# Attention with unscaled probabilities: o multiplied by turned inverses on its way out, and layer 1's weights split on ScalarE and VectorE

### Which function is being tuned?

```python
def _layer(x, wqkv, qs, ksc, wo, lg, lb, w1, b1, w2, b2):
    h = shift_token(x)
    q, k, v = jnp.split(h @ wqkv, 3, axis=-1)          # then split into heads
    q = l2norm(q) * qs
    k = l2norm(k) * ksc
    q, k = rotary_xpos(q, k)
    o = local_attention(q, k, v)     # own and preceding window, causal mask
    x = x + o @ wo
    h = layernorm(shift_token(x)) * lg + lb
    a, g = jnp.split(h @ w1 + b1, 2, axis=-1)
    return x + (a * gelu(g)) @ w2 + b2

# in local_attention
    sim = jnp.where(mask, -jnp.finfo(sim.dtype).max, sim)
    attn = jax.nn.softmax(sim, axis=-1)
    out = jnp.einsum('bhwij,bhwjd->bhwid', attn, bv)
```

### What was edited?

- The four scalings of a beat's probabilities are gone; the probabilities are turned as exp left them.
- `inverses` writes `rinv` for 64 columns of each head and window: one reciprocal with an input that is broadcast, 128x256 in place of 128x4.
- For every 2 beats TensorE turns four 128x128 blocks of `rinv` (`turn_inverses`), ScalarE copies them to `rT`, and VectorE multiplies the bank of o by `rT` into `o_rows` (`scale_result`).
- `oT` is split from `o_rows`, not from PSUM: for the first three banks on GpSimd, for the last on ScalarE and VectorE.
- The split of layer 1's weights in turns 1 to 6 leaves GpSimd (three passes); ScalarE writes the high half behind beat 8's copy, VectorE the low half in two parts around the last bank of o.
- `rn_ready` becomes a third step of `nrm_ready`; `rT` and `o_rows` lie over `sq` and `rs`, `rinv` over `on`.

```diff
--- before.py
+++ after.py
@@ -1188,7 +1188,7 @@
     vv = [sb(f"vv{t}", [P, INNER]) for t in range(NQ)]
     qkT = [sb(f"qkT{w}", [P, HC, C2]) for w in range(2)]
     pr = [[sb(f"pr{g}_{q}", [P, SC]) for q in range(3)] for g in range(2)]
-    mx = sb("mx", [P, BEATS, 2, 2]); rsum = sb("rsum", [P, BEATS, 2, 2]); rinv = sb("rinv", [P, BEATS, 2, 2])
+    mx = sb("mx", [P, BEATS, 2, 2]); rsum = sb("rsum", [P, BEATS, 2, 2])
     on = sb("on", [P, NQ, INNER])
 
     gg = [on[:, q, :] for q in range(2)]
@@ -1204,6 +1204,11 @@
     hh_raws = [sb(f"hh_raw{q}", [P, C2]) for q in range(2)]
     hh = [[hh_hi_all[:, (c + 1) % FK, :] for c in range(FK)], [hh_lo_all[:, c, :] for c in range(FK)],
           [hh_raws[c % 2][:, :] for c in range(FK)]]
+
+    rinv = over("rinv", "on", [P, 4, WINS, 2, DH])
+    rT = [over(f"rT{q}", f"sq{q}", [P, C2]) for q in range(2)]
+    o_rows = [over(f"o_rows{q}", f"rs{q}", [P, C2]) for q in range(2)]
+    RT_BANK, RT_BEATS = 7, (4, 5, 7, 9)
 
     raw_qkv = [over(f"raw_qkv{k}", f"qkT{k}", [P, 3 * INNER]) for k in range(KD)]
     raw_wo = over("raw_wo", "hh_hi", [P, HC, D], skip=2 * C2)
...
@@ -1281,6 +1287,16 @@
     w2_rows = ((slice(0, P), slice(0, FK - 1)), (slice(0, KSZ[-1]), slice(FK - 1, FK)))
 
     blk = ctx.enter_context(nc.Block())
+
+    def next_parts(n):
+
+        st = lambda k, size: stage[:, 0:size].rearrange("p (k n) -> p k n", k=k)
+        if n < 6:
+            whole = [h[:, n - 1, :] for h in wqkv[1]] if n < 3 else [flat(h[:, :, :]) for h in wo[1]] if n == 3 else [h[:, n - 4, :] for h in w1[1]]
+            size = 3 * INNER if n < 3 else HC * D if n == 3 else W1_COLS
+            return 16 * (n if n < 4 else 3 + len(W1_PARTS) * (n - 3)), [(whole[0], whole[1], stage[:, 0:size])]
+        raw = st(FK, FK * D)
+        return 16 * (3 + 2 * len(W1_PARTS) + 4), [tuple(flat(a[rows, c, :]) for a in (*w2[1], raw)) for rows, c in w2_rows]
 
     @blk.sync
     def _(sp):
@@ -1351,29 +1367,6 @@
         pool.memset(hh[0][FK - 1], W_SCALE).then_inc(cst_ready, 1)
         pool.memset(hh[1][FK - 1], 0.0).then_inc(cst_ready, 1)
 
-        def next_weights(n):
-
-            st = lambda k, size: stage[:, 0:size].rearrange("p (k n) -> p k n", k=k)
-            one = slice(0, 1)
-            if n in (1, 2):
-                pool.wait_ge(stage_in, 16 * n)
-                hi, lo = (a[:, n - 1, :] for a in wqkv[1])
-                split_on_pool(nc.gpsimd, hi, lo, stage[:, :], next_ready, 3 * n - 3)
-            elif n == 3:
-                pool.wait_ge(stage_in, 16 * 3)
-                hi, lo = (flat(a[:, :, :]) for a in wo[1])
-                split_on_pool(nc.gpsimd, hi, lo, stage[:, 0:HC * D], next_ready, 6)
-            elif n in (4, 5):
-                pool.wait_ge(stage_in, 16 * (3 + len(W1_PARTS) * (n - 3)))
-                hi, lo = (a[:, n - 4, :] for a in w1[1])
-                split_on_pool(nc.gpsimd, hi, lo, stage[:, 0:W1_COLS], next_ready, 9 + 3 * (n - 4))
-            elif n == 6:
-                pool.wait_ge(stage_in, 16 * (3 + 2 * len(W1_PARTS) + 4))
-                raw = st(FK, FK * D)
-                for j, (rows, c) in enumerate(w2_rows):
-                    hi, lo = (flat(a[rows, c, :]) for a in w2[1])
-                    split_on_pool(nc.gpsimd, hi, lo, flat(raw[rows, c, :]), next_ready, 15 + 3 * j)
-
         def add_x1(n, p):
 
             pool.wait_ge(xc_ready, 2 * n)
@@ -1390,7 +1383,7 @@
                 pool.wait_ge(rot_ready, 8 * n + m + 1)
                 t = qk[m // 2][m % 2]
                 nc.gpsimd.tensor_tensor(t, t, rs[m % 2][:, :], ALU.add).then_inc(added, 1)
-            pool.wait_ge(rn_ready, n + 1)
+            pool.wait_ge(nrm_ready, 3 * n + 3)
             for m in range(2 * NQ):
                 pool.wait_ge(added, 8 * n + m + 1)
                 t = qk[m // 2][m % 2]
@@ -1407,11 +1400,14 @@
                 wait(pool, x_done, 2 * (n + 1 - NP_) + 3)
             if follows:
                 x_halves(nc.gpsimd, mem, (n + 1) % NP_, hs_step, hs_ready, n + 1)
+            for c in range(HC - 1):
+                pool.wait_ge(o_scaled, HC * n + c + 1)
+                nc.gpsimd.tensor_copy(oT[0][:, c, :], o_rows[c % 2][:, :]).then_inc(oT_hi, 1)
+                pool.wait_ge(oT_hi, HC * n + c + 1)
+                nc.gpsimd.tensor_tensor(oT[1][:, c, :], o_rows[c % 2][:, :], oT[0][:, c, :], ALU.subtract).then_inc(oT_ready, 1)
             if n == 0:
                 for k in range(KD):
                     split_on_pool(nc.gpsimd, w1[0][0][:, k, :], w1[0][1][:, k, :], raw_w1[k][:, :], wo_w1_ready, WO_STEPS + 3 * k)
-            if 1 <= n <= 6:
-                next_weights(n)
 
         turns(pool, body)
 
@@ -1520,18 +1516,30 @@
 
         def turn_probs(n, b):
             for g in range(2):
-                pe.wait_ge(probs_scaled, UNITS * n + 2 * b + g + 1)
+                pe.wait_ge(probs_ready, UNITS * n + 2 * b + g + 1)
                 wait(pe, pt_out[g], BEATS * n + b)
                 for c in range(3):
                     last = tr(bank[PT_BANKS[g]][:, c * P:(c + 1) * P], pr[g][b % 3][:, c * P:(c + 1) * P], ident[:, :])
                 last.then_inc(pt_done[g], 1)
+
+        def turn_inverses(n, c):
+            pe.wait_ge(rinv_ready, BEATS * n + 2 * c + 2)
+            if c == 0 and n > 0:
+                pe.wait_ge(x_done, 2 * n)
+            if c > 0:
+                pe.wait_ge(rT_step, 2 * (HC * n + c))
+            for s in range(PAIR):
+                for w in range(WINS):
+                    t = s * L + w * WIN
+                    last = tr(bank[RT_BANK][:, t:t + WIN], rinv[:, (2 * c + s) % 4, w, :, :].rearrange("p g d -> p (g d)"), ident[:, :])
+            last.then_inc(rT_step, 1)
 
         def values(n, b):
             c, s = divmod(b, PAIR)
             for g in range(2):
                 pe.wait_ge(pt_out[g], BEATS * n + b + 1)
             if s == 0 and c >= 2:
-                pe.wait_ge(oT_ready, HC * n + c - 1)
+                pe.wait_ge(o_scaled, HC * n + c - 1)
             t = [pT[g][b % 2] for g in range(2)]
             out = [bank[O_BANKS[c % 2]][g * DH:(g + 1) * DH, :] for g in range(2)]
             v = lambda w, g: vv[WINS * s + w][:, (2 * c + g) * DH:(2 * c + g + 1) * DH]
@@ -1595,6 +1603,8 @@
                     ffn_down(f, 0, 2 * b + 2, 2 * b + 4)
                 if 2 <= b < BEATS + 2:
                     turn_probs(n, b - 2)
+                if b in RT_BEATS:
+                    turn_inverses(n, RT_BEATS.index(b))
                 if b >= 3:
                     values(n, b - 3)
                 if ffn is not None and 2 <= b < 6:
@@ -1648,9 +1658,21 @@
                 rows, col = slice(g0, g0 + FSZ[c]), min(FK - 1 + c, 2 * FK - 2)
                 S(gg[c % 2][0:FSZ[c], :], bank[5 + c % 2][rows, :], ACT.Gelu, bias=b1e[rows, f // NP_, col:col + 1], scale=W_BACK).then_inc(g_ready, 1)
 
+        def inverses_out(n, c):
+            act.wait_ge(rT_step, 2 * (HC * n + c) + 1)
+            wait(act, o_scaled, HC * n + c - 1)
+            S(rT[c % 2][:, :], bank[RT_BANK][:, :], ACT.Copy).then_inc(rT_step, 1)
+
         def result_hi(n, c):
-            act.wait_ge(pv_done, BEATS * n + 2 * c + 2)
-            S(oT[0][:, c, :], bank[O_BANKS[c % 2]][:, :], ACT.Copy).then_inc(oT_hi, 1)
+            act.wait_ge(o_scaled, HC * n + c + 1)
+            act.wait_ge(oT_hi, HC * n + c)
+            S(oT[0][:, c, :], o_rows[c % 2][:, :], ACT.Copy).then_inc(oT_hi, 1)
+
+        def next_hi(n):
+            loaded, parts = next_parts(n)
+            act.wait_ge(stage_in, loaded)
+            for hi, lo, raw in parts:
+                S(hi, raw, ACT.Copy, scale=W_SCALE).then_inc(next_ready, 1)
 
         def squares(n):
             act.wait_ge(xc_ready, 2 * n + 2)
@@ -1664,6 +1686,7 @@
                 gelus(f, 0, FK)
                 return
             wait(act, pv_done, BEATS * n)
+            wait(act, o_scaled, HC * n)
             for t in range(NQ):
                 for w in range(2):
                     m = 2 * t + w
@@ -1676,11 +1699,11 @@
                 S(vv[t][:, :], bank[QB(3 * t + 2)][:, :], ACT.Copy, scale=W_BACK).then_inc(v_ready, 1)
                 if t == 0 and ffn is not None:
                     squares(f)
-            act.wait_ge(nrm_ready, 2 * n + 1)
+            act.wait_ge(nrm_ready, 3 * n + 1)
             S(nrm[:, :, :, :], nrm[:, :, :, :], ACT.Ln).then_inc(nrm_ready, 1)
-            act.wait_ge(nrm_ready, 2 * n + 2)
+            act.wait_ge(nrm_ready, 3 * n + 2)
             wait(act, normed, 8 * n)
-            S(rn[:, :, :, :], nrm[:, :, :, :], ACT.Exp, scale=-0.5).then_inc(rn_ready, 1)
+            S(rn[:, :, :, :], nrm[:, :, :, :], ACT.Exp, scale=-0.5).then_inc(nrm_ready, 1)
 
             def turned(m):
                 act.wait_ge(qk_turned, 8 * n + m + 1)
@@ -1703,9 +1726,11 @@
                 if 2 <= b < BEATS + 2:
                     act.wait_ge(pt_done[1], BEATS * n + b - 1)
                     wait(act, pv_done, BEATS * n + b - 3)
```

(57 more changed lines are left out.)

### What does the profiler show before the change?

How to read it: one execution, slowest core, us unless ns; L and a number is a source line. 1 busy time by engine, 2 the same in 40 slices (tenths; PEclk the granted TensorE clock), 3 DMA queues, 4 the chain that set the end, 5 groups by cost and what they waited for, 6 DMA issues and landing times.

```text
span 2494.8 us, 56196 instructions
## 1 busy us (share of the span) xinstructions
PE 2172.8 (87%) x22158; PEld 1448.1 (58%) x22158; DVE 1805.4 (72%) x5457; ACT 1035.1 (41%) x3115; POOL 678.4 (27%) x528
## 2 busy tenths in 40 slices
PE   6888888866999997697588899988999999999997
PEld 5777777754888886464244444444445444444543
DVE  5555555556777774697688888878777887887885
ACT  2333333321223321254345544544455554455552
POOL 0000000005223320551643444235322344323330
PEclk9999999997999998798699999999999999999999
DMA  3000000003322312330100000000000000000000
GB/s 143 12 12 12 12 12 9 12 10 78 114 82 86 115 45 57 117 112 24 68 14 14 9 12 1 13 12 1 1 5 1 14 18 14 9 18 18 14 18 17
DMA packets 64036, 84.36 MB, mean 34 GB/s; under 512 B 14564, under 2 KB 52024, under 8 KB 63784
## 3 DMA queue, kind: packets, MB, share of 16 engines
q1 hardware_dynamic: 57256, 63.65, 8.1%
q0 software_dynamic: 6528, 17.25, 2.6%
HBM read 59.38 MB, written 21.50 MB: 32 GB/s over the span
## 4 chain that ended last, share of the span: by engine, by line
PE 25%; DVE 20%; ACT 3%; issue 3%; POOL 0%; DMA 0%; DVEq 0%; SPq 0%; ACTq 0%; POOLq 0%
PE bank L1476 4%; PE bank L1492 4%; PE bank L1550 4%; PE bank L1449 3%; DVE qk_rows L1743 2%; PE bank L1526 2%; DVE ss L1748 2%; DVE pr L1776 2%; PE bank L1539 2%; PE bank L1519 1%; DVE pr L1789 1%; DVE pr L1788 1%; PE bank L1517 1%; DVE xn_raw L1815 1%; DVE rs L1746 1%
## 5 line engine op out<-in xcount | busy, mean ns | idle before, releaser
L1392 POOL TENSOR_TENSOR qk_rows<-qk_rows,rs 128x512 f32<-128x512 f32 x128 | 162.5, 1269 | 726.8 <-DVE rs L1747 726.8
L675 ACT ACTIVATE gelu<-p_h,b 128x360 f32<-128x360 f32 x192 | 107.6, 561 | 275.2 <-PE p_h L616 274.4
L1776 DVE CUSTOM_DVE_ANT_0 pr<-bank,mask 128x128 f32<-128x128 f32 (+1 forms) x512 | 158.6, 349 | 56.0 <-PE bank L1519 54.7
L746 POOL DMA_INDIRECT rin<-h_rows,tok x72 | 115.2, 1600 | 223.4 <-PE p_t L602 176.8
L1476 PE MATMUL bank<-xn_hi,w1f_hi 128*128 128x512 f16 (+1 forms) x352 | 136.7, 388 | 37.7 <-ACT on L1649 32.2
L230 ACT ACTIVATE t_f<-p_f 128x32 f32<-128x32 f32 x256 | 50.4, 197 | 267.5 <-PE p_f L158 267.5
L505 POOL TENSOR_TENSOR in_sub<-in_sub,slot_consts 128x1152 f16<-128x1152 f16 (+1 forms) x2 | 8.1, 4060 | 561.2 <-DVE in_sub L497 561.1
L1449 PE MATMUL bank<-wqkv_hi,hs_hi 128*128 128x512 f16 x384 | 146.5, 382 | 12.8 <-DVE wqkv_lo L1270 12.8
L630 PE MATMUL p_y<-w_hi,hid_hi 128*120 128x256 f16 x576 | 157.0, 273 | 0.0
L630 PE MATMUL p_y<-w_hi,hid_lo 128*120 128x256 f16 x576 | 157.0, 273 | 0.0
L630 PE MATMUL p_y<-w_lo,hid_hi 128*120 128x256 f16 x576 | 156.9, 272 | 0.0
(11 more groups left out here) (309 smaller groups left out, 6934.8 us busy)
## 6 DMA issues: line engine op xcount, KB each, us to landing
w_raw<-in_L_ffn_W SPq DMA_DIRECT2D x16, 1024.0 KB, 9.3
expert_rows<-yout SPq DMA_DIRECT2D x24, 360.0 KB, 3.0
xt<-in_xT_tb SPq DMA_DIRECT2D x4, 1024.0 KB, 9.8
h_rows<-rows SPq DMA_DIRECT2D x32, 128.0 KB, 1.7
xr<-in_x_rows SPq DMA_DIRECT2D x8, 512.0 KB, 5.9
x_kept<-x SPq DMA_DIRECT2D x16, 256.0 KB, 2.9
x_chunk<-x_kept SPq DMA_DIRECT2D x16, 256.0 KB, 2.7
out_features<-x SPq DMA_DIRECT2D x16, 256.0 KB, 2.2
```

The costliest lines, as they stand in the source:

```text
L675: nc.scalar.activation(gelu[u % 3][:, :], p_h[u % 3][:, :], ACT.Gelu, bias=b1[c // CPE][:, j:j + 1], scale=1.0 / E_SCALE).then_inc(gelu_re ...
L746: nc.gpsimd.indirect_dma_start(rin[u % 3][:, n, :], None, h_rows, bass.IndirectOffsetOnAxis(tok[:, col:col + 1], 0), bounds_check=T - 1, o ...
L1392: nc.gpsimd.tensor_tensor(t, t, rs[m % 2][:, :], ALU.add).then_inc(added, 1)
L1776: last = V.tensor_tensor_reduce(out=pr[g][b % 3][:, i:j], in0=bank[S_BANKS[g]][:, i:j], in1=mask[:, i:j], scale=-1.0, scalar=3e38, op0=ALU ...
```

### What were the times without the change?

| | |
|---|---|
| time, median of 3 runs | 2491.23 us (2486.6 to 2492.78) |
| profiled execution, its own time | 2496.69 us |
| its span | 2494.8 us |
| PE busy | 2172.8 us (87%) |
| PEld busy | 1448.1 us (58%) |
| DVE busy | 1805.4 us (72%) |
| ACT busy | 1035.1 us (41%) |
| POOL busy | 678.4 us (27%) |
| mean granted clock of TensorE | 0.96 |

### What was expected?

VectorE was taken to set the pace of attention's beats: 3.5 us more a turn, 56 us over 16 turns, less 32 us from moving the weights' split. Sum: 2491 + 56 - 32 = 2515 us, range 2465 to 2550.

### What happened to the run time?

Run time went up by 3.3%.

| | before | after |
|---|---|---|
| time, median | 2488.91 us (4 runs) | 2568.93 us (4 runs) |
| ratio, 95% interval | | 1.033 (1.0285 to 1.0375) |
| span of the profiled execution | 2494.8 us | 2567.7 us |
| VectorE busy | 1805.4 us | 1855.9 us |
| TensorE busy (matmuls) | 2172.8 us | 2187.7 us |

What follows compares the result with a forecast made beforehand.

Steps and rivals of the forecast that it cites:

- The length of the reciprocal: VectorE, each beat of attention: 256 elements a partition take 1.78 us, at 6.4 ns for each element more.
- The delay of a turn: Attention: VectorE's beats grow by about 0.7 us; after waits and extra work, 3.5 us a turn, 56 us over 16.
- The weights' way off GpSimd: Turns 1 to 6: splitting layer 1's weights on ScalarE and VectorE instead of GpSimd wins back 32 us of 37.
- Turned inverses and the walk of oT: Attention, TensorE and GpSimd: four turns of inverses, some 0.45 us each, and oT's path add about 0.5 us a turn.
- The other side: VectorE's reciprocal of 256 takes about 0.35 us, TensorE becomes the limit, about 2455 us; chance of faster by over 0.3%: 0.2.

### Why the prediction had the direction right and the size wrong

**The main cause.** The long reciprocal costs the time, by its length and by its place. It grew from 4 to 256 elements a partition and from 0.17 to 1.75 us, and it stands between the two masks of a beat. The next scores wait for the second mask, so a beat is one loop of scores (0.95 us), mask, reciprocal (1.67 us until the next instruction runs), and mask: 3.82 us in place of 2.6 to 3.2. TensorE waited 17.1 us for masks in the program before and waits 78.8 us after. With the long reciprocal merely put behind both masks it waits 8.2 us, and the kernel took 2526.81 us; with a short reciprocal and a copy instead it took 2497.07 us; as changed it takes 2568.93 us. So of the 113 us by which it lies above the kernel in which only the weights' split was moved (2456.17 us), 42 are the place of the reciprocal, 30 its length, and 41 what the rest of the new scaling costs.

**The length of the reciprocal: right.** From two short ones, 174 ns for 4 elements and 352 ns for 32, the prediction drew a line to 1.78 us for 256; 1.748 us was measured. The Trainium skill, "VectorE: DVE Perf Modes", section "First, the fixed hardware budget", says that the reciprocal runs as an iterative division with a repeat count of 8, while an addition needs one of the engine's stages. The rows agree in kind: the reciprocal takes (1748 - 174) / 252 = 6.2 ns for each element more, against about 1.0 ns for a multiplication that reads PSUM (512 elements in 0.68 us, 256 in 0.41).

**The delay of a turn: mis-sized, and the step that failed.** The prediction priced a beat by the sum of VectorE's work (0.7 us more) and came to 3.5 us a turn; 6.6 us were measured (81.92 against 75.33 us at full clock). Its sum of work was right (5.4 us a turn; VectorE's busy time grew from 61.35 to 66.85 us), but it took that sum for the limit, and let 1.2 us of it vanish in waits that VectorE already had. Instead those waits grew, from 54.7 to 83.2 us for scores in the whole program. With both masks ahead of the reciprocal, and the same work, a turn takes 79.03 us, 3.7 us more than before. The other 2.9 us come from the order alone. That 3.7 lies so near the forecast 3.5 is partly luck: with the short reciprocal a turn is still 1.2 us longer than before, so at most 2.5 us of it are the long reciprocal's work, where the forecast had 3.0, and the inverses' part was put at 0.5. In the changed order VectorE waits 0.5 to 1.0 us in five of seven beats for scores that TensorE could have begun during the reciprocal; it took those scores only after the second mask, and what VectorE had to do meanwhile (a copy, in some beats a product) was too short to fill the gap. Over 16 turns the whole attention part costs 2568.93 - 2456.17 = 113 us where 56 were forecast. The first turn, which has no feed-forward work to fill the waits, lost most: 94.14 against 81.61 us.

**The weights' way off GpSimd: right.** 32 us were forecast and 35 measured: alone, this part brings the kernel from 2491.36 to 2456.17 us, and six turns from 488.93 to 453.69 us. Up to 14 us of it came by way of TensorE's clock, which the forecast didn't name: its mean in those turns rose from 0.97 to 1.00, and the same matmuls were busy 425.77 instead of 439.63 us. VectorE's differences had lasted 3.58 and 3.46 us beside GpSimd's passes instead of 0.69. The Trainium skill, "SBUF — State Buffer", section "Who interferes with whom", says that VectorE and GpSimd share one pair of ports as an exclusive lock, and that a VectorE instruction with two inputs in SBUF contends with a GpSimd instruction that reads SBUF. The trace agrees in kind: one of those differences ended 0.3 us before the end that the profile gives for GpSimd's pass, and the other 0.5 us behind it. In their new place the passes don't meet the gates: 0.95 us for each half of the largest part on VectorE and 1.48 us on ScalarE, at the end of attention.

**Turned inverses and the walk of oT: too small a term.** The prediction put them at 0.5 us a turn, 8 us in all. With the short reciprocal the kernel still takes 41 us more than the kernel before with only the weights' split moved. By the turns of these two traces (spans 2495.5 and 2456.2 us), 14 turns at full clock would lose 1.17 us each, 16 us, in beats where TensorE is busy 34.54 of 35.62 us, since it has 16 transposes of inverses more a turn; the first turn loses 5 us; and about 16 us are turns in which the granted clock of the gates fell to 0.91, 11 of 14 against 3 of 14 (a fourth was longer by 1.8 us at a clock of 1.00). That the denser beats ahead of them bring those dips about is argued from their number, not shown. GpSimd's two passes over a bank of o (0.69 and 1.16 us) ended in time: the matmuls of the projection waited 0.6 us for them in the whole program.

**The other side: refuted in its condition.** The forecast's strongest case for a faster kernel, 2455 us, needed a reciprocal of 0.35 us for 256 elements. It took five times that. The run that replaced it by a reciprocal of 0.17 us and a copy of 0.38 us shows that at 0.55 us the scaling of o through turned inverses doesn't pay: 2497 us, against 2456 for the same kernel with the probabilities scaled as before. TensorE is the limit of its beats already (busy 34.54 of 35.62 us), so 0.35 us would hardly have paid either; no run shows that.

### What carries over to other kernels?

Price a longer instruction twice: by what its engine has to do in a round, and by the loop of waits it stands in; the larger of the two sets the pitch, and a call moved by one place was worth 42 us here. Take a reciprocal before its value is spread: 4 elements and a copy to 256 took 0.55 us here, the reciprocal of 256 took 1.75. Where two changes come together, split them: one half of this change was worth 35 us, and the other hid it under 113. Ask of a stall also what it does to TensorE's clock.

### What did the runs show that was not expected?

- The reciprocal of VectorE grows by 6.2 ns an element from 4 to 256 elements, and the one of 256, whose input is broadcast, lies on the line through the two others (1.75 us against 1.78). No run timed 256 elements without a broadcast.
- In the recurrence a granted clock of 0.50 instead of 1.00 changed neither the busy time that the profile gives for the matmuls, most of them of 16 columns (415.50 and 415.53 us in 480), nor the end of the stage (542.9 and 542.7 us). The mean clock of a run said nothing about its time.
- Turns in which the mean granted clock of the gates fell, to 0.91 with the short reciprocal, were mostly 1.7 to 2.2 us longer: 77.0 to 77.3 us in place of 75.33 with the attention of before, and 78.2 to 78.8 in place of 76.50 with the short reciprocal.
